# A selective scan whose input product dt*u*B moves from SBUF into the two PSUM banks of B's broadcast

## What was changed

The B product is computed for the present step, not for the next, and written over the broadcast itself, which now fills two PSUM banks, one for each half; the scan reads it there and writes to one of three SBUF buffers. TensorE broadcasts B twice, one step ahead, each bank after the scan of its half. The bank of the projections and convolutions is gone: these go through C's bank, the convolutions in two parts of 224 columns. On TensorE a step's accumulation and C broadcast come after the projections and convolutions of the step (a new item "e").

```diff
-        self.pb = ps("l_pb", [128, 512])
+        self.bb = ps("l_bb", [128, 2, 512])
+        self.b0, self.b1 = self.bb[:, 0, :], self.bb[:, 1, :]
         self.pc = ps("l_pc", [128, 512])
-        self.pm = ps("l_pm", [128, 512])
...
 # scalar_program
-            if sig >= 1:
-                e.wait_ge(s["sc"], min(S, NSTEP * i + NSTEP))
             if 1 <= sig <= NSTEP:
...
+                for h in range(2):
+                    e.wait_ge(s[f"f_b{h}"], J.free(f"B{h}", S - 1))
-                e.activation(m.carry[:, :, n], m.hb[(S - 1) % 4][:, :, end], ACT.Copy).then_inc(s["ca"], 1)
+                e.activation(m.carry[:, :, n], m.hb[(S - 1) % 3][:, :, end], ACT.Copy).then_inc(s["ca"], 1)
...
 # tensor_program
-            for q in ((sig + 1,) if sig == -1 else (sig + 1, sig + 2) if sig == 0 else (sig + 2,)):
...
-                    spread(x, m.pb, 0).then_inc(s["p_pb"], 1)
-            if 0 <= sig < NSTEP:
-                if J.use["C", S]:
-                    e.wait_ge(s["f_pc"], J.use["C", S])
-                spread(S, m.pc, 16).then_inc(s["p_pc"], 1)
+            if sig + 1 < NSTEP:
+                x = S + 1
...
+                for h, bank in enumerate((m.b0, m.b1)):
+                    e.wait_ge(s[f"f_b{h}"], J.use[f"B{h}", x])
+                    spread(x, bank, 0).then_inc(s[f"p_b{h}"], 1)
+        elif kind == "e":
...
                 for h in range(2):
-                    ins = e.matmul(m.acc[:, h, 0:448], m.ident[:, :], m.hb[x % 4][:, h, :], start=(n == 0), stop=(n == 15))
+                    ins = e.matmul(m.acc[:, h, 0:448], m.ident[:, :], m.hb[x % 3][:, h, :], start=(n == 0), stop=(n == 15))
                 ins.then_inc(s["accd"], 1)
+            if 0 <= sig < NSTEP:
+                e.wait_ge(s["f_pc"], J.use["C", S])
+                spread(S, m.pc, 16).then_inc(s["p_pc"], 1)
...
 # vector_program
-            if sig + 1 < NSTEP:
-                x = S + 1
-                P, n = divmod(x, 16)
...
-                e.wait_ge(s["p_pb"], J.full("B", x))
-                e.tensor_tensor(m.hb[x % 4][:, :, :], m.dtu[P % 2][:, :, :], bc(m.pb[:, 0:448], 1, 2),
-                                ALU.mult).then_inc(s["f_pb"], 1)
+                for h in range(2):
+                    e.wait_ge(s[f"p_b{h}"], J.full(f"B{h}", S))
+                bu = m.bb[:, :, 0:448]
+                e.tensor_tensor(bu, m.dtu[P % 2][:, :, :], bu, ALU.mult).then_inc(s["bu"], 1)
...
                 e.wait_ge(s["dA"], S + 1)
+                e.wait_ge(s["bu"], S + 1)
                 for h in range(2):
                     ini = 0.0 if c == (6 if kd >= 2 else 0) else m.carry[:, h, n:n + 1]
-                    ins = e.tensor_tensor_scan(m.hb[S % 4][:, h, way], m.dA[S % 3][:, h, way], m.hb[S % 4][:, h, way], ini,
-                                               ALU.mult, ALU.add)
-                ins.then_inc(s["sc"], 1)
+                    e.tensor_tensor_scan(m.hb[S % 3][:, h, way], m.dA[S % 3][:, h, way], bu[:, h, way], ini,
+                                         ALU.mult, ALU.add).then_inc(s[f"f_b{h}"], 1)
```

More of the change, by code:

```diff
@@ L71, in vss_ticks @@
             for h in range(2):
-                out += [(0.5, [("c", i, c, h, part)]) for part in range(4)]
+                out += [(0.8, [("c", i, c, h, part)]) for part in range(2)]
         out += [(0.3, [("h", i, 0, m)]) for m in range(13)]
@@ L79, in vss_ticks @@
                     tick.append(("h", i, j + 1, q))
-                if j + 2 < 7 and 8 <= q:
-                    tick.append(("c", i, j + 2, (q - 8) // 4, (q - 8) % 4))
-            out.append((1.0, tick))
+                if j + 2 < 7 and 8 <= q and q % 2 == 1:
+                    tick.append(("c", i, j + 2, (q - 9) // 4, (q - 9) // 2 % 2))
+            out.append((1.0, tick + [("e", i, sig)]))
         if i + 1 < n:
@@ L306, in bank_uses @@
         if m == 4:
-            return [("pm", ("pt", 7 * i + c))]
+            return [("b1", ("pt", 7 * i + c))]
         if m == 6:
-            return [("pb", ("pi", 7 * i + c)), ("pc", ("pi2", 7 * i + c))]
-    if kind == "c" and item[4] == 0:
-        return [("pm", ("cv", item[1], item[2], item[3]))]
+            return [("b0", ("pi", 7 * i + c)), ("pc", ("pi2", 7 * i + c))]
+    if kind == "c":
+        return [("pc", ("cv",) + item[1:])]
     if kind == "h":
         _, i, j, m = item
[L314 to L332, removed]
+        if m in (0, 3, 5):
+            return [("pc", ({0: "hx", 3: "h0", 5: "h1"}[m], 28 * i + j))]
+    if kind == "s" and item[2] + 1 < NSTEP:
+        return [(f"b{h}", (f"B{h}", NSTEP * item[1] + item[2] + 1)) for h in range(2)]
+    if kind == "e" and 0 <= item[2] < NSTEP:
+        return [("pc", ("C", NSTEP * item[1] + item[2]))]
     if kind == "g":
@@ L336, in bank_uses @@
         if m in (1, 4, 9):
-            return [("pm", ({1: "gm", 4: "gv", 9: "go"}[m], q))]
+            return [("b1", ({1: "gm", 4: "gv", 9: "go"}[m], q))]
         if m in (5, 7):
-            return [("pb", (f"z{(m - 5) // 2}", q))]
+            return [("b0", (f"z{(m - 5) // 2}", q))]
     if kind == "m":
@@ L428, in __init__ @@
         self.spl = [sb(f"l_spl{i}", [96, 448], BF16) for i in range(2)]
-        self.wk = [sb(f"l_wk{i}", [128, 2, 448]) for i in range(12)]
+        self.wk = [sb(f"l_wk{i}", [128, 2, 448]) for i in range(11)]
         self.st = [sb(f"l_st{i}", [128, 4, 6]) for i in range(3)]
@@ L619, in sync_program @@
             q = 7 * i + c
-            e.wait_ge(s["f_pm"], J.free("pt", q))
+            e.wait_ge(s["f_b1"], J.free("pt", q))
             if i:
@@ L742, in scalar_program @@
                 e.activation(m.dt[P % 2][:, :, :], m.dt[P % 2][:, :, :], ACT.Ln).then_inc(s["ln"], 1)
-        elif kind == "c" and item[4] == 3:
-            _, i, c, h, _ = item
-            e.wait_ge(s["p_pm"], J.full("cv", i, c, h))
+        elif kind == "c":
+            _, i, c, h, part = item
+            px = 448 * c + 224 * part
+            e.wait_ge(s["p_pc"], J.full("cv", i, c, h, part))
             if c >= 4 and i:
@@ L947, in tensor_program @@
                     e.wait_ge(s["hd0"], P + 1)
-                e.wait_ge(s["f_pm"], J.use[f"h{h}", P])
-                e.matmul(m.pm[:, 0:448], m.dtw[:, kd, h * 128:h * 128 + 128], m.bcd[32:40, :], start=True,
-                         stop=True).then_inc(s["p_pm"], 1)
+                e.wait_ge(s["f_pc"], J.use[f"h{h}", P])
+                e.matmul(m.pc[:, 0:448], m.dtw[:, kd, h * 128:h * 128 + 128], m.bcd[32:40, :], start=True,
+                         stop=True).then_inc(s["p_pc"], 1)
         elif kind == "c":
             _, i, c, h, part = item
[L953 to L966, removed]
+            e.wait_ge(s["f_pc"], J.use["cv", i, c, h, part])
+            last = 7 * i + min(6, c + 1)
+            e.wait_ge(s["f_pc"], J.free("pi2", last))
+            e.wait_ge(s["f_b0"], J.free("pi", last))
+            e.wait_ge(s["brd"], last + 1)
+            for j in range(9):
+                dy, dx = 4 * part + j // 3, j % 3
+                ins = e.matmul(m.pc[:, 0:224], m.cdiag[:, 9 * h + j, :],
+                               m.grid[:, h, 8 * c + dy:8 * c + dy + 4, dx:dx + 56], start=(j == 0), stop=(j == 8))
+            ins.then_inc(s["p_pc"], 1)
         elif kind == "p":
@@ L972, in tensor_program @@
                 if J.use["pt", q]:
-                    e.wait_ge(s["f_pm"], J.use["pt", q])
+                    e.wait_ge(s["f_b1"], J.use["pt", q])
                 for t in range(4):
-                    ins = e.transpose(m.pm[:, t * 112:t * 112 + 112], m.xi[q % 2][0:112, t, :], m.ident[0:112, 0:112])
-                ins.then_inc(s["p_pm"], 1)
+                    ins = e.transpose(m.b1[:, t * 112:t * 112 + 112], m.xi[q % 2][0:112, t, :], m.ident[0:112, 0:112])
+                ins.then_inc(s["p_b1"], 1)
             elif st == 6:
-                e.wait_ge(s["f_pm"], J.free("pt", q))
-                for h, bank in enumerate((m.pb, m.pc)):
+                e.wait_ge(s["f_b1"], J.free("pt", q))
+                for h, bank in enumerate((m.b0, m.pc)):
                     key = ("pi", "pi2")[h]
-                    name = ("pb", "pc")[h]
+                    name = ("b0", "pc")[h]
                     if J.use[key, q]:
@@ L1176, in vector_program @@
             S = NSTEP * i + sig
-            if sig + 1 < NSTEP:
-                x = S + 1
-                P, n = divmod(x, 16)
+            if 0 <= sig < NSTEP:
+                P, n = divmod(S, 16)
+                kd, c = PIECES[sig // 16]
+                way = slice(None, None, -1) if kd >= 2 else slice(None)
                 if n == 0:
                     e.wait_ge(s["d2"], P + 1)
-                if sig == -1:
+                for h in range(2):
+                    e.wait_ge(s[f"p_b{h}"], J.full(f"B{h}", S))
+                bu = m.bb[:, :, 0:448]
+                e.tensor_tensor(bu, m.dtu[P % 2][:, :, :], bu, ALU.mult).then_inc(s["bu"], 1)
+                if sig == 0:
                     e.wait_ge(s["p_pc"], J.full("pi2", 7 * i + 6))
```

(5 more changed lines are left out.)

140 lines of the change are left out of this document (64 added, 76 removed).

## What the kernel has to compute

```python
def _L1_conv_ref(x, ...):
    ...
    xb = jax.nn.silu(conv3x3_depthwise(xx) + conv_b)              # 256 channels
    xs = jnp.stack([x0, x1, x0[..., ::-1], x1[..., ::-1]], axis=1) # 4 directions
    x_dbl = jnp.einsum('bkdl,kcd->bkcl', xs, x_proj_w)
    dts, Bsm, Csm = jnp.split(x_dbl, [R, R + N], axis=2)           # R = 8, N = 16
    dt = jax.nn.softplus(jnp.einsum('bkrl,kdr->bkdl', dts, dt_projs_w) + ...)
    A = -jnp.exp(A_logs)
    def step(h, t):
        dt_t, u_t, B_t, C_t = t
        h = h * jnp.exp(dt_t[..., None] * A) + (dt_t * u_t)[..., None] * B_t[:, :, None, :]
        y = jnp.einsum('bkdn,bkn->bkd', h, C_t)
        return (h, y)
    ...
```

## Baseline

| | |
|---|---|
| Median of 3 runs | 36,269.08 us (36,162.54 to 36,337.2) |
| The profiled execution | 36,335.85 us, span 36,334.0 us |
| TensorE (PE) busy | 25,215.0 us (69%) |
| VectorE (DVE) busy | 22,426.7 us (62%) |
| GpSimd (POOL) busy | 25,118.3 us (69%) |
| ScalarE (ACT) busy | 11,953.7 us |
| B product, L1187 | x3584, mean 1,078 ns |
| Scan, L1197 | x6144, mean 1,132 ns (1,133 over the whole span), and 1,024 with no carry |
| C product, L1219 | x3584, mean 1,059 ns |
| GpSimd gather, L664, 6,000 to 8,000 us (scans running) | 1,152 in 1,478.32 us: 1.28 us each |
| GpSimd gather, L664, 31,000 to 36,300 us (scans over) | 3,444 in 3,425.26 us: 0.99 us each |

### Its profile

How to read it: one execution, slowest core, us unless ns; L and a number is a source line. 1 busy time by engine, 2 the same in 40 slices (tenths; PEclk the granted TensorE clock), 3 DMA queues, 4 the chain that set the end, 5 groups by cost and what they waited for, 6 DMA issues and landing times.

```text
span 36334.0 us, 293513 instructions
## 1 busy us (share of the span) xinstructions
PE 25215.0 (69%) x101616; PEld 16132.6 (44%) x101616; DVE 22426.7 (62%) x31608; ACT 11953.7 (33%) x20587; POOL 25118.3 (69%) x21604
## 2 busy tenths in 40 slices
PE   6487777778777787787778778786487874454443
PEld 4344454445444444544444445444354443333333
DVE  1178858886886788688858876885158871111111
ACT  1044434444443444344434444342034430010000
POOL 4677757776776677676767776777667766656656
PEclk6698888888888888888888888887688886666666
DMA  2211111111112111111111112111121111211111
GB/s 58 56 53 49 46 56 43 53 47 56 49 44 58 47 51 47 56 50 43 54 52 51 48 49 57 43 53 52 52 59 44 52 54 49 56 53 52 55 47 47
DMA packets 1201868, 1854.06 MB, mean 51 GB/s; under 512 B 391530, under 2 KB 750492, under 8 KB 1200380
## 3 DMA queue, kind: packets, MB, share of 16 engines
q0 software_dynamic: 691200, 1388.65, 14.3%
q1 hardware_dynamic: 509180, 446.64, 3.9%
HBM read 1568.56 MB, written 265.21 MB: 50 GB/s over the span
## 4 chain that ended last, share of the span: by engine, by line
DVE 34%; PE 27%; another core or an unknown queue 16%; issue 15%; POOL 5%; ACT 2%; DMA 1%; DVEq 0%; SPq 0%; ACTq 0%; POOLq 0%
DVE l_wk L1197 14%; PE d_p L928 7%; DVE l_wk L1219 6%; POOL d_g L664 5%; PE l_acc L915 5%; DVE l_wk L1187 5%; DVE d_g L1232 3%; PE d_pr L1066 2%; PE d_pr L1065 2%; PE d_pr L1077 2%; PE l_pm L963 1%; PE d_pr L1131 1%; PE l_pc L885 1%; PE d_pr L1124 1%
## 5 line engine op out<-in xcount | busy, mean ns | idle before, releaser
L664 POOL DMA_INDIRECT d_g<-table,d_idx x21600 | 25118.1, 1163 | 11175.6 <-issue 6449.3
L928 PE MATMUL d_p<-d_g,c_ident 128*128 128x128 f32 x43200 | 6533.0, 317 | 3064.4 <-DVE d_g L1232 1999.3
L928 PEld LDWEIGHTS d_p<-d_g,c_ident 128*128 128x128 f32 x43200 | 6286.5, 228 | 3870.2 <-DVE d_g L1232 2084.1
L915 PE MATMUL l_acc<-l_wk,c_ident 128*128 128x448 f32 x14336 | 7385.4, 645 | 14.3 <-issue 13.6
L1197 DVE TENSOR_TENSOR_SCAN l_wk<-l_wk,l_carry 128x448 f32<-128x448 f32 x6144 | 6713.6, 1133 | 0.0
L1187 DVE TENSOR_TENSOR l_wk<-l_wk,l_pb 128x896 f32<-128x896 f32 x3584 | 3864.5, 1078 | 2632.5 <-PE l_pb L885 1213.3
L1460 DVE BATCH_NORM_STATS2 d_bs<-d_pr 128x6 f32<-128x128 f32 (+1 forms) x1200 | 296.6, 286 | 6751.2 <-remote 3372.8
L707 ACT ACTIVATE l_wk<-l_wk,l_a 128x448 f32<-128x448 f32 x7168 | 4361.7, 656 | 16.3 <-DVE l_wk L1261 3.6
L915 PEld LDWEIGHTS l_acc<-l_wk,c_ident 128*128 128x128 f32 x14336 | 3174.7, 222 | 1884.1 <-issue 1762.6
L885 PE MATMUL l_pc<-l_spl,c_sel 96*128 96x448 bf16 x3584 | 1413.8, 394 | 3711.3 <-DVE l_wk L1219 3495.6
L1219 DVE TENSOR_TENSOR l_wk<-l_wk,l_pc 128x896 f32<-128x896 f32 x3584 | 3797.1, 1059 | 12.4 <-issue 5.0
(11 more groups left out here) (169 smaller groups left out, 23393.1 us busy)
## 6 DMA issues: line engine op xcount, KB each, us to landing
d_g<-table,d_idx POOLq DMA_INDIRECT x21600
table<-d_pst SPq DMA_DIRECT2D x600, 256.0 KB
hd<-d_hst SPq DMA_DIRECT2D x168, 224.0 KB
d_htc<-hd SPq DMA_DIRECT2D x144, 256.0 KB
d_xin<-mid SPq DMA_DIRECT2D x112, 224.0 KB
mid<-d_xo SPq DMA_DIRECT2D x192, 128.0 KB
d_xres<-mid SPq DMA_DIRECT2D x192, 128.0 KB
d_xin<-in_x SPq DMA_DIRECT2D x56, 224.0 KB
```

Of the source, the lines that this page charges most:

```text
L664: e.indirect_dma_start(out=m.g[Q % SLOTS][0:n, j, :], out_offset=None, in_=m.table[k % 2], in_offset=bass.IndirectOffsetOnAxis(ap=m.idx[G ...
L915: ins = e.matmul(m.acc[:, h, 0:448], m.ident[:, :], m.hb[x % 4][:, h, :], start=(n == 0), stop=(n == 15))
L928: ins = e.matmul(m.p0[0:n, t % 2 * 128:t % 2 * 128 + 128], m.ident[0:n, 0:n], m.g[Q % SLOTS][0:n, 4 * p:4 * p + 4, 32 * r:32 * r + 32], st ...
```

## Forecast, written ahead of the run

The prediction took VectorE to bound the kernel while an image is scanned. It summed 36.27 + 0.47 + 0.3 + 0.3 - 0.35 = 36.99 ms and stated 36,950 us, range 36,150 to 37,800.

## Timing with the edit

Run time went up by 5.9%.

The changed kernel takes 38,382.76 us (median of 10 runs, 38,303.53 to 38,494.68) against 36,251.87 us before (median of 10): a ratio of 1.0589, 95% interval 1.0569 to 1.0608. It is 2.13 ms slower. The profiled execution has a span of 38,344.1 us. The mean granted TensorE clock is 0.787, before 0.790, so the clock is not the difference.

A forecast was written before the change was run, and what follows sets the result against it.

The forecast's parts named there:

- VectorE bounds the kernel while an image is scanned: During an image's scan: VectorE is the bound, about 4.4 us a step beside weighing, with few waits (1,194.5 us for TensorE's broadcast).
- The scan directly behind its product: On VectorE: each scan needs the instruction directly ahead, losing about 0.13 us a step, 0.47 ms over 3,584 steps.
- The second broadcast: On TensorE: broadcasting B twice takes 381 ns more a step, showing where VectorE already waits and in some more steps; 0.3 ms.
- The shared C bank: In PSUM: projections and convolutions queue with C, over about 670 projection and 160 convolution ticks; estimated 0.3 ms.
- the credit for quicker gathers: On GpSimd: with an operand in PSUM the scan should stop slowing gathers, buying mostly slack; 0.35 ms credited.
- Its way to a faster kernel: "Remote" waits and pair chains hang on gather timing, so quicker gathers return about 1.4 ms, ending near 35,600 us; chance of faster 0.24.

## Afterwards

### Why the prediction was right in direction and wrong in size

**The main cause.** The change lets GpSimd's gathers run closer together, and beside long unbroken runs of gathers TensorE works slowly, so that VectorE waits for it. With one operand of the scan in PSUM, a scan no longer slows the gathers: 0.94 us for one inside a scan in place of 1.62, 1,008 ns on the mean of all in place of 1,163. In unbroken runs they come every 1.25 us, and late in such runs a broadcast on TensorE often takes 0.70, 1.40, 2.10 or 2.80 us where 0.19 us is usual: over 0.6 us in 64% of the cases where 9 to 12 unbroken spacings lay behind. The share of B broadcasts whose event came over 1.5 us after their start rose from 7.7% to 16.6%. Two runs show it. With only the product written back to SBUF and all else of the change kept, the kernel took 37,221.78 us in place of 38,382.76 (ratios to before 1.0263 and 1.0589), and 5.3% were late: the place costs 1.16 ms. With the product left in PSUM and the gathers spaced at 1.44 us by a 0.33 us clearing on GpSimd behind each, late broadcasts fell to 0.5% and the ratio to 0.9868. A shorter clearing that gave a spacing of 1.28 us brought little: 18.5% late, ratio 1.0524.

The forecast was 36.27 ms and four terms: 0.47 for a scan that needs the product directly ahead of it, 0.3 for the second broadcast of B, 0.3 for the shared C bank, less 0.35 for quicker gathers. They add up to 36.99 ms; 36,950 us was stated, with a range of 36,150 to 37,800, and 38,382.76 was measured. (It read 1.00 us for a gather once the scans are over, where the row has 0.99; nothing hangs on that.) Its points one by one, where "points" are per cent of the time before:

- **VectorE bounds the kernel while an image is scanned: right as far as it went.** But the forecast read VectorE's waits from the row in which TensorE is named as releaser, 1,194.5 us, and called them few. B's product had 2,632.5 us of idle time before, 1,052.0 of it "remote", that is with no releaser that the trace shows. Those waits were the sign of an effect, TensorE slow beside runs of gathers, which the change then made twice as frequent (7.7% to 16.6% of the broadcasts).
- **The scan directly behind its product, 0.47 ms: wrong, alone it cost nothing.** In the kernel before with that order alone, the time was 36,230.30 us against 36,226.08 (ratio 1.0001, 0.9986 to 1.0016). The lost time exists in VectorE's queue and is taken out of its waits for the broadcast, which fell from 2,632.5 to 2,239.8 us. In the changed kernel too VectorE is busy longer, by 394 us; what that costs there was not tested apart.
- **The second broadcast, 0.3 ms: about right, rather high.** Doubling it alone in the kernel before cost 0.15 ms (ratio 1.0049). Two broadcasts, with the product made for the present step, cost 0.63 points on top of the shared bank (0.23 ms). Releasing their banks before the scans brought nothing (1.0282 against 1.0263), so banks held through the scans are no cost.
- **The shared C bank, 0.3 ms: too small.** With the product back in SBUF, a step ahead, and only the shared bank and its order left, the ratio is 1.0200, 0.73 ms. Part of it is the plan: its search then found 3.207 scan ticks to a weighing where the kernel before has 3.139, and the gap between the scans of the last two images grew from 1,951 to 2,369 us. Setting the old pace in the changed kernel brought back 0.29 ms (38,089.07 against 38,382.76). The rest was not taken apart.

**The step that failed is the credit for quicker gathers.** The forecast saw that a scan with an operand in PSUM would stop slowing the gathers, and that came; it held that this buys "mostly slack", 0.35 ms in the kernel's favour. The reading behind it, that VectorE barely waits for gathers (375.0 us), was right: it waited 409.6 us for them after. But what faster gathers would collide with was put at nothing. They slowed TensorE, and the term came out at 3.26 points, 1.18 ms, against the kernel. So the direction was partly luck: the largest term on the slow side cost nothing, and the largest part of the loss was booked as a gain. The parts 0.73 + 0.23 + 1.18 make the 2.13 ms measured but for rounding, as they must, being differences along one chain of kernels; the forecast had 0.3 + 0.3 + 0.47 - 0.35, 0.72 ms. Its way to a faster kernel rested on the right clue, that the "remote" waits hang on the gathers, with the sign the wrong way round: it is the quicker gathers that make them longer.

Between the first and the last B product of each of the 8 images, the loss reads off the trace as VectorE's idle time: 3,227 us before, 3,538 with the product written to SBUF, 4,545 in the changed kernel, 2,537 with spaced gathers. Waits over 8 us are 1,050 us of it before, 634 with the product in SBUF, 995 in the changed kernel and 27 with spaced gathers. So long stalls were as much a part of the kernel before; what the change added to it is shorter waits.

On the slowed gathers, the Trainium skill, page "SBUF — State Buffer", section "Who interferes with whom", states that a VectorE instruction with two SBUF inputs contends with a GpSimd instruction that reads SBUF. The trace agrees, for a gather that reads its indices from SBUF: 1.62 us beside a scan with both inputs in SBUF, 0.94 with one in PSUM. The same section says of the SBUF ports that "PE and ACT never wait on anyone." TensorE is nevertheless slowed beside runs of gathers, in the stall shown to 2.80 us for a broadcast; the measurement decides that it is held up, and no run here shows that a port does it.

**What stays open.** Why a run of gathers slows TensorE, and why in steps of 0.70 us, was not found; whether GpSimd's issuing or the transfers that it starts do it was not separated. The granted clock does not show it. The late broadcasts do not go with the landing of instruction packets: of those in the changed kernel 17% have one between 2 us before their start and their event, of the same stretches shifted at random 27%. Whether the kernel before, given the same spacing, gains as much was not tried.

### What to carry to other kernels

Before crediting or discounting a faster engine off the critical path, ask what its faster stream runs into: here a contention between VectorE and GpSimd had been pacing the gathers, and the move that removed it cost 1.16 ms. Read the whole idle time of a group, "remote" included, and not only the row with a named releaser; where the event of a matmul comes long after its recorded start, look at what other engines did without a break in the meantime. A dense stream of indirect gathers beside TensorE work can be worth spacing: here 0.2 us more from one gather to the next was worth 6.8% of the changed kernel's time, and 1.3% against the kernel before.

### What the runs showed of the hardware that was not expected

- **TensorE slow beside runs of indirect gathers.** After 9 to 12 unbroken spacings of about 1.25 us (11 to 15 us of gathers), 78% of the B broadcasts of the changed kernel had their event over 1.5 us after their start. With gathers 1.44 us apart it was 4% of the 401 broadcasts behind runs as long. A spacing of 1.28 us did not help (18.5% late over the run), one of 1.44 us did (0.5%); nothing between was tried.
- **The slow matmuls come in steps.** For a broadcast of 448 columns in bf16 right behind another matmul, the events lie 0.19 us apart where the full clock is granted (2.4 GHz) and 0.37 us where half is (1.2 GHz); those that lie further apart pile up at 0.70, 1.40, 2.10 and 2.80 us at either grant.
- **A GpSimd clearing can be nearly free.** The 0.17 us clearing behind a gather moved the gathers' spacing from 1.25 to 1.28 us only: it takes the place of most of an issue gap of 0.30 us, and 0.16 us of gap is left behind it. The 0.33 us one moved it to 1.44.
- **A dependent pair need not cost anything in the end.** Made alone, the scan directly behind its product added 0.11 ms of idle time ahead of the scans, and the kernel's time did not move (ratio 1.0001).
